# Adding weighted expert products to x: one DVE instruction from PSUM in place of an ACT copy and a POOL addition

### Which function is being tuned?

```python
gate = softmax(x @ W_gate + b_gate)                    # 8 experts
top_g, top_i = top_k(gate, 2)
combine = sum(one_hot(top_i, 8) * top_g[..., None], axis=2)
expert_out = einsum('bsd,edf->bsef', x, W_experts) + b_experts
moe_out = einsum('bsef,bse->bsf', expert_out, combine)
x = x + tanh(g_ffn[1]) * (attn_out + moe_out)   # the branch works on layernorm(x)
```

### Which lines change?

The copy on ACT and the addition on POOL go away, with the buffer `part`. DVE has a new function that reads the product in PSUM, multiplies it by the weight and adds `xres`, in one instruction for each expert; the bank is released by it. Its calls stand at new places of DVE's list. The first normalisation steps, the attention's addition and all of TensorE's work stay as they are.

```diff
-        part = lin[0:LQ].rearrange("p w k n -> p (w k n)")[:, 0:E * D].rearrange("p (e n) -> p e n", e=E)
...
-                    "p": (st2[0], "exp"), "q": (st2[1], "exp"), "E": (weighed, "e1"), "F": (weighed, "e3"),
-                    "H": (weighed, "e5"), "I": (weighed, "e7")}
+                    "p": (st2[0], "exp"), "q": (st2[1], "exp"), "E": (added, "e1"), "F": (added, "e3"),
+                    "H": (added, "e5"), "I": (added, "e7")}
...
-            def weigh_experts(j, b):
...
+            def combine_experts(j, b):
+                dve.wait_ge(*moe.after(f"ps{j}", b))
+                dve.wait_ge(*gate_s.after("scaled", b))
+                for e in (2 * j, 2 * j + 1):
+                    dve.wait_ge(*(added.after(f"e{e - 1}", b) if e else path.after("n3.xn", b)))
+                    stt(xres[:, b], shared("EFHI"[j], b)[0:LQ, 0, e % 2 * D:(e % 2 + 1) * D], cgS[b][:, e:e + 1], xres[:, b],
+                        ALU.mult, ALU.add).then_inc(added.sem(b), 1)
...
             qk_lo(0)
+            combine_experts(0, 0)
             xT_lo(2, 3)
+            combine_experts(1, 0)
+            combine_experts(2, 0)
+            combine_experts(3, 0)
             max2(1, 0)
...
             row_stats(3, 3)
+            combine_experts(0, 1)
+            combine_experts(1, 1)
             max2(1, 2)
+            combine_experts(2, 1)
+            combine_experts(3, 1)
             probs2_lo(1, 1)
             max2(0, 2)
             xT_lo(3, 3)
+            combine_experts(0, 2)
             v2_lo(3)
             gate_max(3)
             probs2_lo(0, 1)
             gate_top(3)
             gate_weights(3)
+            combine_experts(0, 3)
             qk_lo(3)
             norm2(1)
+            combine_experts(1, 2)
             max2(0, 3)
+            combine_experts(2, 2)
             probs2_lo(0, 2)
             max2(1, 3)
+            combine_experts(3, 2)
+            combine_experts(1, 3)
             probs2_lo(1, 2)
             probs2_lo(1, 3)
             norm2(2)
+            combine_experts(2, 3)
             probs2_lo(0, 3)
+            combine_experts(3, 3)
             norm2(3)
...
-            def add_experts(j, b):
...
```

More of the change, by code:

```diff
@@ L236, in flamingo_kernel @@
         moe = chains("moe", "ps0 ps1 ps2 ps3")
-        weighed = chains("weighed", "e0 e1 e2 e3 e4 e5 e6 e7")
         added = chains("added", "e0 e1 e2 e3 e4 e5 e6 e7 o")
@@ L1018, in _ @@
             xT_hi(2, 3)
-            weigh_experts(0, 0)
             exp1(2)
-            weigh_experts(1, 0)
-            weigh_experts(2, 0)
-            weigh_experts(3, 0)
             qk1_hi(3)
@@ L1045, in _ @@
             probs2_hi(1, 1)
-            weigh_experts(0, 1)
-            weigh_experts(1, 1)
-            weigh_experts(2, 1)
             normalise(3, 3)
-            weigh_experts(3, 1)
             xT_hi(3, 3)
-            weigh_experts(0, 2)
             exp2(0, 1)
@@ L1059, in _ @@
             exp2(0, 2)
-            weigh_experts(0, 3)
             probs2_hi(0, 2)
-            weigh_experts(1, 2)
-            weigh_experts(2, 2)
-            weigh_experts(3, 2)
             max2_copy(3)
-            weigh_experts(1, 3)
             exp2(1, 2)
@@ L1071, in _ @@
             exp2(0, 3)
-            weigh_experts(2, 3)
             probs2_hi(0, 3)
-            weigh_experts(3, 3)
         @block.vector
@@ L1577, in _ @@
             rstd(2, 3)
[L1578 to L1581, removed]
             rstd(3, 2)
             add_attention(0)
-            add_experts(0, 1)
             rstd(3, 3)
[L1586 to L1594, removed]
             add_attention(1)
-            add_experts(2, 3)
             add_attention(2)
-            add_experts(3, 3)
             add_attention(3)
```

### Where does the old version spend its time?

The page is one execution under the profiler, slowest core; times in us unless marked ns, Lnnn a source line. Parts: engine busy times, 40 slices in busy tenths (PEclk is TensorE's granted clock), DMA queues, the critical chain, the costliest instruction groups (busy, mean ns, idle before and its releaser), DMA issues.

```text
span 153.3 us, 3947 instructions; the slowest of 8 cores (148.2 to 153.3 us)
## 1 busy us (share of the span) xinstructions
PE 128.9 (84%) x1485; PEld 97.3 (63%) x1485; DVE 97.3 (63%) x217; ACT 87.3 (57%) x185; POOL 96.6 (63%) x168
## 2 busy tenths in 40 slices
PE   6759599963999799489969689999899999998880
PEld 2235359652896669477757568588798558757560
DVE  0339989459348787826685486267996955770641
ACT  3238742681069736493345546744895577958740
POOL 8736916799639898774598431772001599489093
PEclk9978955998589999987999999999999999999699
DMA  3896798971002120008700000000000100000102
GB/s 111 214 278 210 170 249 228 331 243 57 4 0 68 45 94 4 0 5 222 283 5 4 0 0 0 2 4 2 4 0 4 30 0 6 0 0 4 30 4 60
DMA packets 6398, 11.41 MB, mean 74 GB/s; under 512 B 992, under 2 KB 2424, under 8 KB 6380
## 3 DMA queue, kind: packets, MB, share of 16 engines
q1 hardware_dynamic: 6380, 11.16, 25.3%
HBM read 10.70 MB, written 0.46 MB: 73 GB/s over the span
## 4 chain that ended last, share of the span: by engine, by line
PE 40%; POOL 23%; issue 13%; ACT 8%; DVE 5%; DMA 5%; SPq 2%; POOLq 1%; ACTq 0%; DVEq 0%
PE path_ps L338 17%; PE quad L338 15%; DMA xres<-in_x 5%; POOL ln_rs L1447 4%; POOL ln_sh L1450 4%; POOL wex L1475 2%; POOL ln_ve L1444 2%; PE quad L584 2%; POOL xres L1529 2%; ACT pT L902 2%; ACT xn L825 2%; POOL p_lo L1458 2%; PE path_ps L413 1%; PE quad L460 1%; POOL wex L1474 1%
## 5 line engine op out<-in xcount | busy, mean ns | idle before, releaser
L1529 POOL TENSOR_TENSOR xres<-xres,lin 112x256 f32<-112x256 f32 x32 | 24.9, 781 | 12.6 <-ACT lin L921 10.8
L921 ACT ACTIVATE lin<-quad,cgS 112x256 f32<-112x256 f32 x32 | 13.4, 471 | 8.7 <-PE quad L338 8.3
L825 ACT ACTIVATE xn<-xres,ln_sh,ln_rs 112x255 f32<-112x255 f32 (+1 forms) x16 | 9.6, 599 | 11.7 <-POOL ln_sh L1450 11.7
L1458 POOL TENSOR_TENSOR p_lo<-pT,p_hi 125x448 f16<-125x448 f32 (+1 forms) x8 | 12.6, 1582 | 4.3 <-ACT p_hi L853 4.1
L338 PE MATMUL quad<-wexs_hi,xT_hi 128*112 128x512 f16 x32 | 12.6, 393 | 0.8 <-ACT pT L902 0.8
L338 PE MATMUL quad<-wexs_hi,xT_lo 128*112 128x512 f16 x32 | 12.6, 395 | 0.0
L338 PE MATMUL quad<-wexs_lo,xT_hi 128*112 128x512 f16 x32 | 12.6, 394 | 0.0
L1257 DVE TENSOR_TENSOR p_lo<-pT,p_hi 112x896 f16<-112x896 f32 x8 | 9.3, 1162 | 4.7 <-ACT p_hi L910 4.6
L413 PE MATMUL path_ps<-cst,xn 112*128 112x112 f32 x32 | 6.7, 294 | 6.4 <-ACT xn L825 6.0
L1444 POOL TENSOR_SCALAR ln_ve<-ln_mv 112x1 f32<-112x1 f32 x16 | 4.5, 282 | 10.8 <-DVE ln_mv L1142 10.0
L1249 DVE TENSOR_REDUCE mx<-quad 112x8 f32<-112x896 f32 x8 | 8.7, 1083 | 4.1 <-PE quad L565 4.1
(11 more groups left out here) (208 smaller groups left out, 478.2 us busy)
## 6 DMA issues: line engine op xcount, KB each, us to landing
wex<-in_w_exp SPq DMA_DIRECT2D x4, 512.0 KB, 9.0
ctf<-in_ctx_T SPq DMA_DIRECT2D x4, 375.0 KB, 4.8
keys<-in_ctx_n SPq DMA_DIRECT2D x4, 375.0 KB
lin<-in_w_lin SPq DMA_DIRECT2D x5, 256.0 KB, 5.8
last_ex<-in_last_rows SPq DMA_DIRECT2D x4, 256.0 KB, 10.2
last<-in_last_rows SPq DMA_DIRECT2D x1, 516.0 KB, 6.6
wqk<-in_w_qk SPq DMA_DIRECT2D x1, 512.0 KB, 8.7
xres<-in_x SPq DMA_DIRECT2D x4, 112.0 KB, 5.1
```

The source lines that it names most:

```text
L825: act.activation(xn[b][:, 0:w], xres[:, b, 0:w], ACT.Identity, bias=ln_sh[b][:], scale=ln_rs[b][:])\
L921: act.activation(part[:, e, :], shared("EFHI"[j], b)[0:LQ, 0, n * D:(n + 1) * D], ACT.Identity, scale=cgS[b][:, e:e + 1]).then_inc(weighed ...
L1458: pool.tensor_tensor(p0(p_lo, b)[:, :, cs, :, 0:LQ].rearrange("p r c j q -> p r (c j) q"), p0T(b)[:, :, cs].rearrange("p r c (j q) -> p r ...
L1529: pool.tensor_tensor(xres[:, b], xres[:, b], part[:, e, :], ALU.add).then_inc(added.sem(b), 1)
```

### What were the times without the change?

| | before |
|---|---|
| time, median of 3 runs | 156.53 us (156.01 to 158.07) |
| profiled execution, span of its slowest core (no other time of it is on record) | 153.3 us (cores 148.2 to 153.3) |
| PE busy | 128.9 us (84%) |
| DVE busy | 97.3 us (63%) |
| ACT busy | 87.3 us, of it the 32 weighted copies (L921) 13.4 |
| POOL busy | 96.6 us, of it the 32 additions (L1529) 24.9 |
| 94 to 106 us: PE, DVE, ACT, POOL busy | 11.99, 7.58, 6.52, 5.90 |
| 106 to 118 us | 10.98, 9.87, 10.26, 1.14 |
| 118 to 126 us | 7.89, 6.32, 4.30, 5.93 |
| 126 to 138 us | 12.00, 8.02, 9.07, 9.16 |
| 138 to 143 us | 3.98, 1.56, 4.38, 3.81 |
| 143 to 153 us | 5.87, 3.57, 3.51, 5.12 |

### What happened to the run time?

Change in run time: +4.7%.

The changed kernel takes 162.89 us (median of 4 runs, 162.49 to 164.86) against 156.27 us (median of 4, 155.40 to 158.07): a ratio of 1.0474, with a 95% interval of 1.0363 to 1.0585. It is slower. (The ratio leaves out executions that ran in a slower state of the chip, so it is not the quotient of the two medians, 1.042.)

The account below looks back on a forecast made before the run. It took TensorE as the bound from 118 us on, lengthened by waits from DVE's order: 2.6 + 0.8 + 0.7 - 0.8 = 3.3 us more, so 159.8 us, range 156.5 to 162.8.

Parts of the forecast that it names:

- The mechanism: DVE's order: 32 added instructions, about 15.5 us more in chains, give TensorE waits it doesn't have in the kernel before.
- the places in batches 1 to 3: Score product after batch 1's additions 2.6 us late; two more maxima in batches 2 and 3, 0.8 us; tail, 0.7 us.
- the credits: 0.5 us given back by ACT copies and POOL additions at the end, 0.3 us by gaps that take up delay.
- The price of one addition on DVE: 484 ns, from the nearest form: a PSUM product times a per-row factor plus x.
- the additions on POOL and the copies on ACT carried little: POOL: last normalisation starts at 121.50, its statistics end at 121.25 anyway; ACT: 0.83 us at 138.75 gives back only 0.2.
- The additions of batch 1: Between statistics (121.25) and x's lower half (125.00): eight, 3.9 us against 0.75 idle; maximum ends near 128.4, score product 2.6 late.
- The additions of batches 2 and 3 ahead of two more maxima: Further on in DVE's order, they stand ahead of two more maxima and cost about 0.8 us more.
- the two in the tail: Two additions stand ahead of the last lower half of the probabilities and cost about 0.7 us.
- 0.5 us given back by ACT and POOL at the end: Removed ACT copies and POOL additions at the end of the kernel return 0.5 us.
- 0.2 of it: ACT's 0.83 us at 138.75, ahead of the exponentials, lies beside a product needing about as long, so gives back 0.2 us.
- 0.3 us by TensorE's gaps: Gaps take up 0.3 us of the delay.

### Why was the prediction right in direction and too small?

The measured outcome has one main cause: DVE takes its instructions in the order of its list, and the 32 additions, 481 ns each and in chains, stand in that list ahead of maxima and bank releases for which TensorE waits. On a core at full clock the stretch from batch 0's experts to the end grew from 60.8 to 66.0 us, all of it idle time of TensorE. With the same instructions on DVE in another order it took 63.3 us. In the changed kernel one maximum stood behind two additions and a lower half for 1.6 us after its scores were there. The Trainium skill, "TensorE: Matmul & The Clock Gate", section "Architectural detail: the array is 16× 32×32, not 1× 128×128", says that the queues of ACT and DVE are strictly first in, first out; the trace agrees.

The prediction said 159.8 us, slower by 3.3 us, in a range up to 162.8; measured were 162.89 us, slower by 6.6. The mechanism and the places in batches 1 to 3 were right; the credits, the missing batch 0 and the clock were not. Point by point:

- The price of one addition on DVE, put at 484 ns after a residual addition of the same form, was right (481 ns).
- That the additions on POOL and the copies on ACT carried little was right, more so than forecast: ACT lost 12.6 us of busy time and POOL 25.9 us, and TensorE's waits for ACT did not become shorter.
- The additions of batch 1 were to make one score product 2.6 us late, because the maximum ahead of it ends late. The additions of batch 1 made it 2.5 us late, in two waits: 1.3 us for a bank freed by an addition and 1.2 us for the maximum. With batch 1 alone put back on ACT and POOL the stretch took 63.6 us, 2.4 less.
- The additions of batches 2 and 3 ahead of two more maxima were put at 0.8 us, the two in the tail at 0.7. The wait at the scores of batch 3 is 1.1 us, and the stretch from the last experts' products to the end grew from 7.3 to 8.0 us. With these two batches put back on ACT and POOL 1.8 us came back, so the 0.8 us were too few and the 0.7 us right.
- The step that failed first is the credit: 0.5 us given back by ACT and POOL at the end (a reason was given only for 0.2 of it), and 0.3 us by TensorE's gaps. Next to nothing of it came: one gap of TensorE of 0.1 us closed. From TensorE's last matmul to the end of the core's span it is 3.8 us in both kernels, and TensorE's old waits for ACT, 0.5, 0.4 and 0.8 us, are as long as before. In the kernel's code each of these three is for an instruction of ACT that reads a product TensorE has just made, so when TensorE comes late its releaser comes as late.
- The sum also started too late: batch 0 was left out. TensorE waits there 0.8 us for a bank that the third pair of additions frees, while the early copy on ACT had freed it in time. With ACT's copies put back to free the banks, and the additions left on DVE, the stretch from batch 0's experts to batch 1's fell from 27.3 to 26.5 us, against 26.4 in the kernel before. Without the credit and with 0.9 us for batch 0 the sum is 2.6 + 0.8 + 0.7 + 0.9 = 5.0 us, against 5.2 at full clock.
- The sum knew nothing of the clock. The time is that of the slowest of eight cores. In both profiled executions three cores had a stretch of 6.8 us at half clock (1.2 GHz) between 104 and 119 us. Before, these cores had reached batch 0's experts early, at 85.7 to 88.3 us, against 91.3 us on the slowest, and were not the slowest. After, one of them had started at 91.6 us, and it is the slowest.

The last point in rows, by stretches of the changed kernel. The columns are the stretch, its length, the busy time of PE, of its weight loads, of DVE, ACT and POOL, then the granted clock. Core 3, the slowest:

```profile
106.00:118.00 12.00, 10.98 (x137) 10.18 (x135) 8.77 (x24) 7.98 (x19) 1.05 (x3) 0.73 0.01 2
```

Core 5 of the same execution:

```profile
106.00:118.00 12.00, 11.61 (x176) 9.84 (x174) 10.38 (x35) 8.13 (x17) 0.72 (x1) 1.00 0.04 12
```

Core 3 took 69.2 us from batch 0's experts to the end and core 5 took 66.0, with the same waits for DVE: the low clock cost 3.2 us. On the slowest core before, a shorter low stretch near the end cost 1.1 us (61.9 against 60.8 on the core at full clock). So 2.1 us of the 7.5 us between the two profiled spans are clock, 5.2 are waits, and 0.2 us is the later start. For the 6.6 us between the medians the share of the clock is not known. Whether the change makes such a stretch on a late core likelier, or only two executions met it differently, stays open: three cores of eight had one in both, and two to five had one in the profiled executions of the four other kernels that were run.

### What carries over to other kernels?

An instruction that replaces two on other engines is not priced by its duration against theirs, but by what stands behind it in the list of the engine that gets it: follow each wait of the bounding engine that this list releases. Here a copy on ACT and an addition on POOL were worth more than one instruction fewer, because the engine that did it all also makes what the matrix engine waits for next; the copy alone, with the addition left on DVE, gave nothing back over the whole kernel. Do not credit gaps of the bounding engine against a delay before you know that what ends them is independent of it: here 0.3 us were credited and 0.1 came.

### What did the runs show of the hardware?

The addition on DVE of 112 x 256 float32 took 481 ns with the expert's product in PSUM and a weight for each row, and 443 ns with the weighted copy in SBUF and a constant factor; the difference, 1.2 us for 32 of them, is small beside the 5.2 us of waits. On cores at full clock the stretches from batch 0's experts to the end agreed within 0.1 us in one execution (66.0 and 66.1 on five cores of the changed kernel), while the spans of the eight cores differed by 8.4 us, by their starts and their clocks.
